# Ternary layers placed inside the latent attention's stream of head pairs, and a prologue without barriers

### Which function is being tuned?

```python
x = x + attn_a0(layernorm(x))     # multi-head latent attention, 16 heads
x = x + ternary(layernorm(x))     # the same weights both times
x = x + delta(layernorm(x))       # gated delta rule
x = x + ternary(layernorm(x))
x = x + attn_a1(layernorm(x))     # latent attention, other weights
x = x + ffn(layernorm(x))
x = x + attn_b(layernorm(x))
x = x + ffn(layernorm(x))

def ternary(x):                   # weight (256, 256), bias (256)
    scale = mean(abs(weight))
    z = weight / (scale + 1e-10)
    wt = scale * ((z > 0.5) - (z < -0.5))
    return x @ (weight + (wt - weight)).T + bias
```

### Which lines change?

The two standalone ternary sublayers go. `mla_sublayer` takes their work in: the first call runs the ternary layer that follows it (`after_attention`), the second call the one that precedes it. Batch b's ternary layer is spread over slots 5 to 7 of a later (first call) or earlier (second call) batch; batch 7 of the first call comes after the stream, batches 0 and 1 of the second call before it. The bias is added to x on GpSimd, no longer by a product. The ternary weight is made once, stored to DRAM and read back in the second call. Attention weights are loaded in the same block in which the stream runs, in an order of need and behind separate semaphores; only batch 0 of x is loaded before it; the rows `q_pe` come contiguously and are copied into `wq` by GpSimd; the delta weights are requested in the first attention's block. `q_nope`, `q_pe0`, `q_pe1`, and the temporaries of the ternary weight lie in space that the stream uses later.

```diff
@@ load_inputs
-            for b in range(NB):
-                sp.dma_start(core.x[:, b], ins["x"][b]).then_inc(core.ready, 16)
+            sp.dma_start(core.x[:, 0], ins["x"][0]).then_inc(core.ready, 16)
@@ mla_sublayer: the block with loads and weight products is removed; new helpers
+        def ternary_bias_pool(pool, b):
+            pool.wait_ge(*core.ln_out(ternary_at(b), NT))
+            pool.wait_ge(tern.loaded, 32 * (call + 1))
+            nc.gpsimd.tensor_tensor(core.x[:, b], core.x[:, b],
+                                    t_bias[:].broadcast_to([P, NT, D]), ALU.add)\
+                .then_inc(tern.bias_added, 1)
+        def ternary_transposes_pe(pe, b):
+            pe.wait_ge(*core.ln_out(ternary_at(b), NT))
...
+            transpose_tokens_pe(core, b_prep, core.xn, None, b)\
+                .then_inc(core.xnT_in_psum.sem, 1)
+        def ternary_y_pe(pe, b):
+            pe.wait_ge(*core.xnT_ready(ternary_at(b), 1))
...
+            for t in range(NT):
+                for c in range(KC):
+                    last = nc.tensor.matmul(b_prep[:, t * D:(t + 1) * D],
+                                            core.xnT[:, c, t * P:(t + 1) * P], w_ste[:, c],
+                                            start=(c == 0), stop=(c == KC - 1))
+            last.then_inc(tern.y_in_psum, 1)
+        def ternary_add_dve(dve, b):
+            dve.wait_ge(tern.y_in_psum, done + b + 1)
+            dve.wait_ge(tern.bias_added, done + b + 1)
+            xb = core.x[:, b].rearrange("p t d -> p (t d)")
+            nc.vector.tensor_tensor(xb, xb, b_prep[:, :], ALU.add).then_inc(tern.added, 1)
@@ the stream's block, SyncE
+                for dst, name in early:              # w_lat, norm_w
+                    sp.dma_start(dst, ins[f"{tag}{name}"][:]).then_inc(g.small_in, 16)
+                for dst, name in tables:
+                    sp.dma_start(dst, ins[name][:]).then_inc(g.small_in, 16)
+                sp.dma_start(t_bias[:], ...).then_inc(tern.loaded, 16)
+                if after_attention:
+                    sp.dma_start(w[:], ins["f0_w"][:]).then_inc(tern.loaded, 16)
+                else:
+                    sp.dma_start(w_ste[:], tern.w_rows).then_inc(tern.loaded, 16)
+                for dst, name in queries:            # q_nope, k_nope, q_pe0, q_pe1
+                    sp.dma_start(dst, ins[f"{tag}{name}"][:]).then_inc(g.queries_in, 16)
+                for dst, name in outputs:            # w_v, w_o
+                    sp.dma_start(dst, ins[f"{tag}{name}"][:]).then_inc(g.outputs_in, 16)
+                if after_attention:
+                    for b in range(1, NB):
+                        sp.dma_start(core.x[:, b], ins["x"][b]).then_inc(core.others_in, 16)
                 for w_ in following:
                     w_.issue(sp)
@@ TensorE
+                if not after_attention:
+                    ternary_transposes_pe(pe, 0)
+                    ternary_y_pe(pe, 0)
                 prep_early_pe(pe, -1)
                 prep_lat_pe(pe, -1, range(NT))
+                query_weights_pe(pe, 0)
                 prep_late_pe(pe, -1)
+                query_weights_pe(pe, 1)
+                if after_attention:
+                    ternary_sum_pe(pe)
+                else:
+                    ternary_transposes_pe(pe, 1)
+                    ternary_y_pe(pe, 1)
+                output_weights_pe(pe)
+                weights_ready_pe(pe)
                 project_pe(pe, 0)
...
+                    if ternary_in(it) is not None:
+                        if p == 6:
+                            ternary_transposes_pe(pe, ternary_in(it))
+                        if p == 7:
+                            ternary_y_pe(pe, ternary_in(it))
                     if n <= PAIRS_ALL:
                         transposes_pe(pe, n, 0)
@@ VectorE
                     if n + 2 < PAIRS_ALL:
                         rope_dve(dve, n + 2)
                     if it + 1 < NB and p == 4:
                         prep_norm_dve(dve, it)
+                    if ternary_in(it) is not None:
+                        if p == 5:
+                            ternary_stats_dve(dve, ternary_in(it))
+                        if p == 6:
+                            ln_normalize_dve(core, dve, ternary_at(ternary_in(it)), ternary_in(it))
+                        if p == 7:
+                            ternary_add_dve(dve, ternary_in(it))
@@ GpSimd
+                    if ternary_in(it) is not None:
+                        if p == 5:
+                            ln_rstd_pool(core, pool, ternary_at(ternary_in(it)))
+                        if p == 6:
+                            ternary_bias_pool(pool, ternary_in(it))
                     spread_pool(pool, n)
@@ build
-        mla_sublayer(core, mla, "a0_", [])
         with ExitStack() as weights_ctx:
             w = delta_weights(core, weights_ctx)
-            ternary_sublayer(core, ternary, 0, [w])
+            mla_sublayer(core, mla, ternary, 0, [w])
             delta_sublayer(core, w)
-        ternary_sublayer(core, ternary, 1, [])
```

More of the change, by code:

```diff
@@ L270, with __init__, mla_sublayer, mla_at @@
 AHEAD = 4
-def mla_sublayer(core, g, tag, following):
-    nc, ins = core.nc, core.ins
+class Ternary:
+    def __init__(self, ctx, core):
+        nc = core.nc
+        sem = lambda name: ctx.enter_context(nc.semaphore(name))
+        self.loaded, self.ones_set = sem("t_loaded"), sem("t_ones_set")
+        self.row_sum_ready, self.sum_in_psum = sem("t_row_sum_ready"), sem("t_sum_in_psum")
+        self.weight_step, self.w_stored = sem("t_weight_step"), sem("t_w_stored")
+        self.bias_added, self.y_in_psum = sem("t_bias_added"), sem("t_y_in_psum")
+        self.added = sem("t_added")
+        self.w_rows = nc.dram_tensor("t_w_ste_rows", (P, KC, D), F32).ap()
+WEIGHT_STEPS = 8
+def mla_sublayer(core, g, tern, call, following):
+    nc, ins = core.nc, core.ins
+    tag = f"a{call}_"
+    after_attention = call == 0
+    done = call * NB
+    staged = 4 * (call + 1)
+    def mla_at(b):
+        if after_attention:
+            return max(b, 2 * b - 2) - 1
+        return 2 * b
+    def ternary_at(b):
+        if after_attention:
+            return 2 * b + 2 if b < NB - 2 else NB - 1 + b
+        return 2 * b - 1
     with ExitStack() as ctx:
@@ L290, in mla_sublayer @@
         q_scale = sb("q_scale", [P, NT, 2])
[L292 to L354, removed]
@@ new lines, in mla_sublayer @@
+        area = sb("area", [P, H * QL])
+        q_nope = area[:].rearrange("p (h l) -> p h l", h=H)
+        probs = area[:, 0:AHEAD * SCORE_COLS].rearrange("p (a k) -> p a k", a=AHEAD)
+        probsT = area[:, AHEAD * SCORE_COLS:AHEAD * SCORE_COLS + 8 * P].rearrange(
+            "p (j k) -> p j k", j=2)
+        oT = area[:, H * QL - 2 * T:H * QL].rearrange("p (j t) -> p j t", j=2)
+        k_nope = sb("k_nope", [P, H, CL])
+        w_v = sb("w_v", [P, H, CL])
+        w_o = sb("w_o", [P, H, D])
@@ L356, in mla_sublayer @@
+        t_bias = sb("t_bias", [P, 1, D])
+        w_ste = sb("t_w_ste", [P, KC, D])
         lat = sb("lat", [P, NT, LAT])
@@ L370, in mla_sublayer @@
         q = sb("q", [P, 2, 2, T])
-        rope1 = sb("rope1", [P, 2, T])
-        rope2 = sb("rope2", [P, 2, T])
+        q_pe0 = q[:].rearrange("p a b t -> p (a b t)").rearrange("p (h r) -> p h r", h=H)
+        rope = sb("rope", [P, 2, 2, T])
+        rope1, rope2 = rope[:, 0], rope[:, 1]
+        q_pe1 = rope[0:QL1].rearrange("p a b t -> p (a b t)").rearrange("p (h r) -> p h r", h=H)
         nmax = sb("nmax", [P, AHEAD, NT])
@@ L376, in mla_sublayer @@
         wide_recip = sb("wide_recip", [P, 2, NT, P])
[L377 to L385, removed]
+        early = [(w_lat[:], "w_lat"), (norm_w[:], "norm_w")]
+        tables = [(cos_tok[:], "cos_tok"), (sin_tok[:], "sin_tok"), (ms_scale[:], "ms_scale"),
+                  (q_scale[:], "q_scale"), (cosT[:], "cosT"), (sinT[:], "sinT")]
+        queries = [(q_nope, "q_nope"), (k_nope[:], "k_nope"), (q_pe0, "q_pe0"),
+                   (q_pe1, "q_pe1")]
+        outputs = [(w_v[:], "w_v"), (w_o[:], "w_o")]
+        early_in = 16 * (len(early) + len(tables)) * (call + 1)
+        queries_in, outputs_in = 16 * len(queries) * (call + 1), 16 * len(outputs) * (call + 1)
+        if after_attention:
+            w = sb("t_w", [P, KC, D])
+            ones, row_sum = sb("t_ones", [P, P]), sb("t_row_sum", [P, 1])
+            scale, inv = sb("t_scale", [P, 1]), sb("t_inv", [P, 2])
+            z, up, down, wt = (w_out[:, 2 * n:2 * n + 2] for n in range(4))
+            delta = sb("t_delta", [P, KC, D])
         b_prep, b_q, b_s, b_pT, b_o, b_y = (core.bank[0], core.bank[1], core.bank[3:5],
@@ L390, in mla_sublayer, with after_ternary, mla_stats_dve @@
         PAIRS_ALL = NB * PAIRS
+        def after_ternary(eng, sem, b):
+            if after_attention:
+                if b >= 3:
+                    eng.wait_ge(sem, b - 2)
+            else:
+                eng.wait_ge(sem, done + b + 1)
```

(151 more changed lines are left out.)

188 lines of the change are left out of this document (61 added, 127 removed).

### What does the profiler show before the change?

One profiled execution on the slowest core, in us unless ns is written; L12 is line 12 of the kernel. 1 busy time (PEld: TensorE's weight loads), 2 busy tenths in 40 slices (PEclk: granted clock), 3 DMA queues, 4 the chain that ended last, 5 costly groups with the idle time before them and its releaser, 6 DMA issues. The chain is left out here.

```text
span 3851.4 us, 89209 instructions
## 1 busy us (share of the span) xinstructions
PE 3481.0 (90%) x35196; PEld 2811.1 (73%) x35196; DVE 2369.1 (62%) x6031; ACT 1895.2 (49%) x4673; POOL 778.6 (20%) x797
## 2 busy tenths in 40 slices
PE   4999987999999999999997779998899977769998
PEld 3777755888888888888886457776688855547887
DVE  2666644777777787878775246665555545545554
ACT  1555523666666666666664045554444323434442
POOL 1322211223222222222222022322100011110000
PEclk8999977999999999999998589999999988889999
DMA  2000020000000000000000220000000000000000
GB/s 90 1 1 1 1 114 20 16 22 16 22 16 22 20 22 22 19 19 19 19 19 10 67 81 1 1 1 1 1 1 1 1 1 1 1 1 1 1 1 23
DMA packets 56949, 67.24 MB, mean 17 GB/s; under 512 B 11092, under 2 KB 46166, under 8 KB 54998
## 3 DMA queue, kind: packets, MB, share of 16 engines
q1 hardware_dynamic: 56534, 61.53, 5.1%
HBM read 59.22 MB, written 2.29 MB: 16 GB/s over the span
## 5 line engine op out<-in xcount | busy, mean ns | idle before, releaser
L1164 DVE SCALAR_TENSOR_TENSOR d_acc<-d_raw,d_taps,d_acc 128x255 f32<-128x255 f32 (+2 forms) x1152 | 642.8, 599 | 147.1 <-ACT d_raw L1154 133.4
L1389 ACT COPY d_power<-bank 128x768 f32<-128x768 f32 x320 | 259.1, 810 | 218.7 <-PE bank L1382 218.7
L2170 ACT ACTIVATE m_probs<-bank,m_nmax 128x128 f32<-128x128 f32 (+1 forms) x512 | 166.2, 436 | 264.9 <-DVE m_nmax L2162 264.9
L1152 ACT ACTIVATE d_acc<-bank,d_tap_bias,d_taps 128x256 f32<-128x256 f32 x384 | 196.0, 561 | 167.0 <-PE bank L1133 159.3
L536 POOL TENSOR_TENSOR a_q<-a_rope 64x512 f32<-64x512 f32 x128 | 163.3, 1276 | 320.4 <-DVE a_rope L526 276.6
L526 DVE TENSOR_TENSOR a_rope<-bank,a_sinT 32x512 f32<-32x512 f32 x256 | 177.4, 693 | 5.6
L576 ACT ACTIVATE a_probs<-bank,a_nmax 128x128 f32<-128x128 f32 x256 | 93.6, 366 | 168.3 <-DVE a_nmax L567 168.3
L513 PE MATMUL bank<-a_latT,a_wq 128*128 128x256 f32 x512 | 169.3, 413 | 5.4 <-DVE a_rope L526 4.5
L603 ACT COPY a_probsT<-bank 128x512 f32<-128x512 f32 (+1 forms) x260 | 137.3, 580 | 55.6 <-PE bank L594 54.6
L1192 POOL TENSOR_TENSOR d_qT<-d_acc,d_sigm 128x512 f32<-128x512 f32 x64 | 84.4, 1319 | 369.5 <-ACT d_sigm L1174 369.5
L184 POOL TENSOR_TENSOR rstd<-var_eps,minus_half 128x2 f32<-128x2 f32 x66 | 47.1, 714 | 552.8 <-DVE var_eps L166 531.3
(11 more groups left out here) (293 smaller groups left out, 9369.8 us busy)
## 6 DMA issues: line engine op xcount, KB each, us to landing
d_alpha<-d_alpha_rows SPq DMA_DIRECT2D x64, 256.0 KB, 3.4
d_g_decay<-d_running_rows SPq DMA_DIRECT2D x32, 258.0 KB, 3.5
a_w_o<-in_a_w_o SPq DMA_DIRECT2D x2, 2048.0 KB
a_q_nope<-in_a_q_nope SPq DMA_DIRECT2D x2, 1536.0 KB
x<-in_x SPq DMA_DIRECT2D x8, 256.0 KB, 4.1
d_wk<-in_d_wk SPq DMA_DIRECT2D x1, 2048.0 KB
d_wq<-in_d_wq SPq DMA_DIRECT2D x1, 2048.0 KB
d_wv<-in_d_wv SPq DMA_DIRECT2D x1, 2048.0 KB
```

Of the source, the lines that this page charges most:

```text
L1152: nc.scalar.activation(acc[:, r % 3, j], b_proj[:, j * T:(j + 1) * T], ACT.Identity, scale=taps[:, r // 2, h, 3:4], bias=tap_bias[:, r // ...
L1164: last = nc.vector.scalar_tensor_tensor(out=acc[:, r % 3, j, d:T], in0=raw[:, r % 2, j, 0:T - d], scalar=taps[:, r // 2, h, 3 - d:4 - d], ...
L1389: nc.scalar.copy(power[:], b_step[:, :, 0:3 * P]).then_inc(g.step_out, 1)
L2170: last = nc.scalar.activation(probs[:, s % 2, i, cols], heads[:, i, cols], ACT.Exp, bias=nmax[:, s % 2, t, i:i + 1])
```

### What were the times without the change?

| | before |
|---|---|
| median of three runs | 3859.91 us |
| profiled execution, its own time | 3853.21 us |
| its span | 3851.4 us |
| TensorE busy | 3481.0 us (90%) |
| VectorE busy | 2369.1 us (62%) |
| ScalarE busy | 1895.2 us (49%) |
| GpSimd busy | 778.6 us (20%) |

### What happened to the run time?

New time over old: 0.970, so faster.

The changed kernel takes 3744.31 us (median of four runs, 3740.58 to 3746.03) against 3859.68 us; the ratio is 0.970 with a 95% interval of 0.9684 to 0.9717. That is 115 us less; 125 were forecast.

The account below looks back on a forecast made before the run. TensorE was taken as the streams' limit, busy 400.73 of 425 us. Savings of 29 + 68 + 86 less 58 us for inserted batches gave 125 us: 3735 us from 3859.9, range 3700 to 3770.

Parts of the forecast that it names:

- a serial chain at half clock: Standalone ternary loop in the kernel before: taken as serial at a granted clock of 0.50, 65 us for eight batches.
- The head start of the first stream: Before the first attention's stream: batch 0 prepared during loads, first query projection at 42 us, not 71.33; minus 29 us.
- The gap between first stream and delta: From last output product to the ternary loop's end: 79 us shrink to an 11 us tail for batch 7; minus 68.
- The prologue of the second attention: From delta's last residual to the second attention's first projection: 137 us shrink to about 51 by overlapping loads; minus 86.
- stalls absorbed by other slack: Smaller error: stalls of the inserted batches vanish in other slack, kernel at 3705 us; called likelier, no chance of its own.
- weights that come late: Smaller error: late weights and a throttled prologue, kernel at 3765 us; called likelier, no chance of its own.
- The 13 ternary batches inserted into the streams: Inside both streams: 2.3 us TensorE work at full clock plus 2.2 us stall, 4.5 us each, 58 us added.
- VectorE and GpSimd have room: Inside the streams: these two engines were said to have room for the inserted batches' work; no size of its own.
- the stretch behind the second stream: After the second stream's end: the prediction named no change there, so its sum holds no term for it.
- The strongest way to the other side: Streams: 14 us per inserted batch spends the 183 us saved, 3861 us; chances 0.01 within 0.2%, 0.02 slower by more.

### Why was the prediction right, and which term was off?

**The main cause.** The kernel gained 115 us because two separate ternary sublayers, whose loops ran at half the TensorE clock (8.09 us a batch at a granted clock of 0.50), left the path, and because two serial prologues were overlapped with their loads. By stage, in the profiled executions: 27 us before the first attention's stream of head pairs, 69 between it and the delta sublayer, 90 between delta and the second attention's stream; 69 were paid back inside the two streams, and 12 more were lost behind them. With 2 us from delta itself these add up to the 107 us between the two profiled spans; the kernel before was profiled in an execution 6 us below its median, the changed one in an execution 2 us above.

**The half clock of the standalone loops was a large part, and its cause was not in the forecast.** The prediction called the standalone loop a serial chain at half clock and did not ask why the clock was low. The kernel before, changed only so that the bias product contracts 128 rows instead of one, ran that loop at a granted clock of 1.00, 3.97 us a batch, and took 3797.5 us, 62 us less than before. With the bias moved to GpSimd and nothing else it took 3792.9 us, 66 us less than before. The changed kernel with the one-row bias product back took 3781.6 us, 78 less than before. Not all that it loses against the changed kernel is the product: VectorE's normalization there collides with a GpSimd addition, and TensorE's wait for it is 0.95 us longer in twelve of the 13 batches inside the streams. Moving the bias and merging the layers together give 115, not 66 + 78 = 144: to a good part they remove the same lost time. On top of the moved bias, merging is worth 49 us (3792.9 to 3744.3). In the traces of these two kernels that is 27 us before the first stream, and 34 and 56 us on either side of delta, less 69 us in the streams and 4 behind them. The merged batches, at 5.3 us each, are dearer than those of the standalone loop with its bias on GpSimd, at 3.4; so it is the prologues, the setup and the barriers around the loops that pay, and how much each of them pays is not shown.

**The terms that held.** The head start of the first stream was forecast as 29 us and is 27.4. The gap between first stream and delta: 68, measured 68.8. The prologue of the second attention: 86, measured 90.2. That these prologues really overlap is shown: with every engine made to wait for all loads the kernel took 3785.3 us (3770.5 to 3790.2), 41 more. Neither of the smaller errors that the prediction named as likelier, stalls absorbed by other slack (3705 us) and weights that come late (3765 us), occurred.

**The terms that were mis-sized.** The 13 ternary batches inserted into the streams were put at 4.5 us each, 58 us in all: 2.3 us of TensorE work at full clock and a 2.2 us wait for a normalization that stands behind the rope (the rotation of the queries) on VectorE. They cost 5.3 us each, 69 us. The wait was there, 2.1 us in twelve batches and 1.1 in the thirteenth. What was wrong is the work "at full clock": after ten of the 13 waits the granted clock stood at 0.50 for 3.4 us. An estimate from these rows: 3.4 us of full work at half clock cost some 1.7 us, ten times 17 us, or 1.3 a batch. The work itself was a little less than forecast: with the normalization put ahead of the reciprocal and the rope the wait is gone, the clock stays at 1.00, a batch costs 1.6 to 2.0 us, and the kernel takes 3703.0 us. The statement that VectorE and GpSimd have room held: with the TensorE work of these batches and its wait left out, all other engines' work kept, the streams have their old length within 3.3 us and the kernel takes 3678.0 us. The second miss is the stretch behind the second stream, which the sum put at nothing and which grew by 12 us. Together the terms miss by -2, +1 and +4 us on the three stretches that were shortened, in the order of time, by -11 on the batches and by -12 behind the streams; with 2 us gained in delta they bring the forecast 125 down to the 107 us of the profiled executions. The medians are 115 us apart, since the kernel before was profiled in an execution shorter than its median; that they lie nearer to the forecast is luck and no merit of the sum.

The Trainium skill, page "TensorE: Matmul & The Clock Gate", section "What's actually happening", says that the clock has two states, 1.2 and 2.4 GHz, chosen by how busy the engine has recently been. The half clock behind ten of the 13 waits agrees with it. The standalone loop shows that busy time as the profile counts it does not tell which state holds: with one-row products TensorE was busy 18.53 of 20 us at 0.50, with 128-row products 16.62 of 20 us at 1.00.

**What stays open.** The 11.9 us behind the second stream are in code that was not touched. The two stretches, before and after (span us, then busy us of PE, PEld, DVE, ACT and POOL, granted clock, DMA):

```profile
2684.18:3851.40 1167.22, 1023.55 (x7540) 812.47 (x7540) 613.87 (x1262) 455.93 (x1272) 84.14 (x83) 0.95 0.01 3
2565.23:3744.30 1179.07, 1035.56 (x7540) 819.34 (x7540) 613.88 (x1262) 456.13 (x1272) 84.14 (x83) 0.94 0.01 3
```

Every engine ran as many instructions as before. VectorE, ScalarE and GpSimd are busy as long as before, and TensorE is busy 12.0 us longer, at a slightly lower granted clock. That points to more TensorE work done at half clock, and not to a wait for another engine. Why more of it fell at half clock is not known: the changed kernel and its variants with the ternary layers in the streams take 1177.9 to 1179.3 us there, the two kernels with standalone loops and another bias 1173.8 and 1175.6, and of the kernel before only one execution was profiled.

**The strongest way to the other side**, two slots (the periods of a head pair, 5.9 us each) lost for each inserted batch beside its TensorE work, would have cost 14 us a batch. It did not occur: the dearest merged version cost 7.5 us a batch.

### What carries over to other kernels?

Before a loop at half clock is moved or merged, ask what holds its clock. Here it was a product of one row against a row of ones, there only to add a bias: with 128 rows in its place two small loops got 62 us shorter, and with an addition on GpSimd 66. When work is put into a stream that one engine bounds, price the wait that it brings and the half clock behind the wait, not only its busy time; a wait of 2.1 us cost 3.2 on average. And look at the order on the feeding engine first: one normalization put ahead of the reciprocal and the rope was worth 41 us.

### What did the runs show of the hardware that was not expected?

- A granted clock of 0.50 can hold through a loop in which TensorE is busy 59.35 of 65 us. With one-row products in it the clock was 0.50; with as many products of 128 rows and the same output shape it was 1.00, and without them it was 1.00 though TensorE was busy only 15.57 of 20 us. Inside a stream of full products the same one-row products left the clock at 0.98.
- A wait of 2.1 us in an otherwise busy stream was followed by 3.4 us at half clock in ten of 13 cases. Taking the waits away, 27 us in sum, gave 41 us, half as much again.
- VectorE's normalization from SBUF to SBUF (two of 128x256) took 0.73 us alone and 1.68 us when GpSimd's 64x512 addition of 1.33 us began 0.2 us after it. The Trainium skill, page "SBUF — State Buffer", section "Who interferes with whom", says that such a VectorE instruction can take a pair of ports that it shares with GpSimd, and that the loser is blocked for the whole instruction of the other. The 0.95 us lost here agree with that, as if one of the two instructions had been held back for the better part of the addition; no run tested the ports by themselves.
